# Opening of a two-layer graph kernel: two weight chunks in plain fp32, mixing batch by batch, transposes between the batches

## The diff under test

- Weight loads: chunk 1 of the two wvo weights comes before x of pair 0, chunks 2 and 3 before x of pair 1. x of pair 1 goes into buffers of its own and waits for nothing. The gravity weights now go where x of pair 0 was, behind its splits; the language weights come in two halves, with a semaphore each.
- wvo chunk 1 is a plain fp32 product like chunk 0 and runs ahead of the mixing, half of it ahead of the test of the low parts; chunks 2 and 3 stay in three passes.
- The mixing goes batch by batch, and waits for each tile's high and low part by itself. Transposes of h of pair 0 run tile by tile, two ahead of each batch of pair 1's mixing.
- The projection weights are not doubled; the guard of the norms is a quarter and the scale of d2 four times as large to make up for it.
- The first projection takes its chunks as they come. Two of four tiles of h of pair 0 are normalized on VectorE in place of ScalarE; splits are spread anew over VectorE, ScalarE and GpSimd. The exponentials of the gates and the mask of the diagonal are made later.

```diff
-                  diag[:].rearrange("p b j n -> p (b j n)").rearrange("p (c e) -> p c e", e=D)]
+        x1_raw = [k_nm[:].rearrange("p t n -> p (t n)").rearrange("p (j f) -> p j f", f=D),
+                  diag[:].rearrange("p b j n -> p (b j n)").rearrange("p (j f) -> p j f", f=D)]
+        wg_raw = [x_raw[:, 2 * half:2 * half + 2] for half in range(2)]
         wv_s, wo_s, wvo_raw = zl_t, zg_t, y0
...
             sp.dma_start(mask[:], adj.rearrange("(j p) m -> p j m", p=P)).then_inc(adj_loaded, 16)
+            load_wvo(1)
             for t in range(T):
                 sp.dma_start(x_raw[:, t], x_pairs[0][:, t]).then_inc(x0_loaded[t], 16)
-            load_wvo(1)
             sp.dma_start(bias_b[:], bias.broadcast_to([P, D])).then_inc(bias_loaded, 16)
+            for v in range(2, C):
+                load_wvo(v)
+            for b in range(PAIR):
+                sp.dma_start(x1_raw[b], x_pairs[1][:, tiles_of(b)]).then_inc(x1_loaded[b], 16)
+            for half in range(2):
+                cs = slice(2 * half, 2 * half + 2)
+                sp.dma_start(wl_raw[:, cs], w_lang_c[:, cs]).then_inc(wl_loaded[half], 16)
+            for t in range(T):
+                sp.wait_ge(x0_split[t], 1)
+            for half in range(2):
+                sp.dma_start(wg_raw[half], w_grav_c[:, 2 * half:2 * half + 2]).then_inc(wg_loaded, 16)
             sp.dma_start(scal[:, 0:1], gate.broadcast_to([P, 1])).then_inc(gates_loaded, 16)
             sp.dma_start(scal[:, 1:2], log_sigma.broadcast_to([P, 1])).then_inc(gates_loaded, 16)
-            for v in range(2, C):
-                load_wvo(v)
-            sp.wait_ge(x0_split_even, PAIR)
-            sp.wait_ge(x0_split_odd, PAIR)
-            for b in range(PAIR):
-                sp.dma_start(x_raw[:, tiles_of(b)], x_pairs[1][:, tiles_of(b)]).then_inc(x1_loaded[b], 16)
-            sp.dma_start(wl_raw[:], w_lang_c).then_inc(wl_loaded, 16)
-            for half in range(2):
-                sp.dma_start(wg_raw[half], w_grav_c[:, 2 * half:2 * half + 2]).then_inc(wg_loaded, 16)
...
-            for t in (0, 2):
-                pool.wait_ge(x0_hi, t + 1)
-                lo(x_s[1][:, t], x_raw[:, t], x_s[0][:, t]).then_inc(x0_split_even, 1)
-            pool.wait_ge(mix_made, 1)
-            nc.gpsimd.affine_select(out=mask[:], in_=mask[:], compare_op=ALU.not_equal, fill=0.0, base=0,
-                                    pattern=[[P, J], [-1, N]], channel_multiplier=1).then_inc(mask_made, 1)
-            pool.wait_ge(wvo_in_hi, 3)
+            pool.wait_ge(x0_hi, 1)
+            lo(x_s[1][:, 0], x_raw[:, 0], x_s[0][:, 0]).then_inc(x0_split[0], 1)
+            pool.wait_ge(wvo_in_hi, 1)
             lo(wv_s[1][:, 2], wv_raw[:, 2], wv_s[0][:, 2]).then_inc(wv_lo[2], 1)
-            pool.wait_ge(wvo_in_hi, 4)
+            pool.wait_ge(wvo_in_hi, 2)
             lo(wo_s[1][:, 2], wo_raw[:, 2], wo_s[0][:, 2]).then_inc(wo_lo[2], 1)
             norm_factors(0, 0, 0, 2)
-            pool.wait_ge(wvo_in_hi, 5)
-            lo(wv_s[1][:, 3], wv_raw[:, 3], wv_s[0][:, 3]).then_inc(wv_lo[3], 1)
+            pool.wait_ge(wvo_in_hi, 4)
+            lo(wo_s[1][:, 3], wo_raw[:, 3], wo_s[0][:, 3]).then_inc(wo_lo[3], 1)
+            x1_lo(0)
             norm_factors(0, 1, 2, T)
-            pool.wait_ge(x1_hi, 1)
-            lo(x_s[1][:, tiles_of(0)], x_raw[:, tiles_of(0)], x_s[0][:, tiles_of(0)]).then_inc(x1_split, 1)
+            x1_lo(3)
+            for c in (1, 2):
+                pool.wait_ge(wl_hi[c], 1)
+                lo(wl_s[1][:, c], wl_raw[:, c], wl_s[0][:, c]).then_inc(wl_split[c], 1)
...
+            pool.wait_ge(mix_made, 1)
+            nc.gpsimd.affine_select(out=mask[:], in_=mask[:], compare_op=ALU.not_equal, fill=0.0, base=0,
+                                    pattern=[[P, J], [-1, N]], channel_multiplier=1).then_inc(mask_made, 1)
...
+            def x1_his(b):
+                act.wait_ge(x1_loaded[b], 16)
+                for j in range(J):
+                    hi(x_s[0][:, J * b + j], x1_raw[b][:, j]).then_inc(x1_hi, 1)
+
+            def save_wvo(c):
+                act.wait_ge(wvo_ready, c + 1)
+                act.wait_ge(wv_lo[C - 1], 1)
+                nc.scalar.copy(wvo_raw[:, c], bank[WVO[c]][:]).then_inc(wvo_saved, 1)
...
-            for v in range(1, C):
+            for v in range(2, C):
                 act.wait_ge(wvo_loaded[v], 32)
                 hi(wv_s[0][:, v], wv_raw[:, v]).then_inc(wvo_in_hi, 1)
                 hi(wo_s[0][:, v], wo_raw[:, v]).then_inc(wvo_in_hi, 1)
-            act.wait_ge(gates_loaded, 32)
-            nc.scalar.activation(scal[:, 2:3], scal[:, 0:1], ACT.Exp, scale=-1.0).then_inc(gates_exp, 1)
-            nc.scalar.activation(scal[:, 3:4], scal[:, 1:2], ACT.Exp).then_inc(gates_exp, 1)
             act.wait_ge(mix_ready, T)
-            for b in range(PAIR):
-                act.wait_ge(x1_loaded[b], 16)
-                hi(x_s[0][:, tiles_of(b)], x_raw[:, tiles_of(b)]).then_inc(x1_hi, 1)
-            for t in (0, 1):
-                normalize(0, 1, 0, t, h[0], mixed).then_inc(h_ready, 1)
-            for t in (2, 3):
-                normalize(0, 2, 0, t, h[0], mixed).then_inc(h_ready, 1)
-            for c in range(C):
-                act.wait_ge(wvo_ready, c + 1)
-                act.wait_ge(wv_lo[C - 1], 1)
-                nc.scalar.copy(wvo_raw[:, c], bank[WVO[c]][:]).then_inc(wvo_saved, 1)
+            x1_his(0)
+            normalize(0, 1, 0, 0, h[0], mixed).then_inc(h0_ready[0], 1)
+            x1_his(1)
+            save_wvo(0)
+            save_wvo(1)
+            normalize(0, 2, 0, 2, h[0], mixed).then_inc(h0_ready[2], 1)
+            save_wvo(2)
+            save_wvo(3)
+            act.wait_ge(wl_loaded[0], 16)
+            hi(wl_s[0][:, 1], wl_raw[:, 1]).then_inc(wl_hi[1], 1)
             ht_his(0)
             act.wait_ge(wg_loaded, 32)
             for half in range(2):
-                nc.scalar.activation(wg_raw[half], wg_raw[half], ACT.Identity, scale=2.0).then_inc(wg_doubled, 1)
-            for half in range(2):
-                act.wait_ge(wg_doubled, half + 1)
                 hi(wg_s[0][:, 2 * half:2 * half + 2], wg_raw[half]).then_inc(wg_hi, 1)
             for c in range(C):
                 act.wait_ge(wvo_saved, c + 1)
                 hi(wvo_s[0][:, c], wvo_raw[:, c]).then_inc(wvo_hi, 1)
+            act.wait_ge(gates_loaded, 32)
+            nc.scalar.activation(scal[:, 2:3], scal[:, 0:1], ACT.Exp, scale=-1.0).then_inc(gates_exp, 1)
+            nc.scalar.activation(scal[:, 3:4], scal[:, 1:2], ACT.Exp).then_inc(gates_exp, 1)
...
-                    dve.wait_ge(h_ready, t + 1)
+                    dve.wait_ge(h0_ready[t], 1)
...
-            def mix_outs(k):
-                for t in range(T):
+            def mix_outs(k, b):
+                for t in (J * b, J * b + 1):
                     mix_sum(k, t)
-                    if t:
-                        tile_mean(0, k, t - 1)
+                for t in (J * b, J * b + 1):
                     tile_stats(0, k, t, mixed, mix_out)
-                tile_mean(0, k, T - 1)
+                for t in (J * b, J * b + 1):
+                    tile_mean(0, k, t)
+
+            def h0_of(t, done):
+                dve.wait_ge(lns[0]["rstd_made"], done)
+                nc.vector.tensor_scalar(h[0][:, t], mixed[:, t], ln[0]["mv"][:, t, 0:1], ln[0]["rstd"][:, t:t + 1],
+                                        ALU.subtract, ALU.mult).then_inc(h0_ready[t], 1)
...
 
...
-                nc.vector.tensor_scalar(guarded[:], norm2[:, 0, :], EPS * EPS, None, ALU.max).then_inc(r_guarded, 1)
+                nc.vector.tensor_scalar(guarded[:], norm2[:, 0, :], EPS * EPS / 4, None, ALU.max).then_inc(r_guarded, 1)
...
-            x0_lo(1)
             dve.wait_ge(mix_lo_summed, 1)
             nc.vector.reduce_sum(mix_lo_sum[:], bank[LO_SUM][:, 0:J], axis=AX_X).then_inc(mix_lo_known, 1)
-            x0_lo(3)
-            dve.wait_ge(wvo_in_hi, 1)
-            lo(wv_s[1][:, 1], wv_raw[:, 1], wv_s[0][:, 1]).then_inc(wv_lo[1], 1)
-            dve.wait_ge(wvo_in_hi, 2)
-            lo(wo_s[1][:, 1], wo_raw[:, 1], wo_s[0][:, 1]).then_inc(wo_lo[1], 1)
+            for t in range(1, T):
+                x0_lo(t)
             dve.wait_ge(bias_loaded, 16)
-            mix_outs(0)
-            dve.wait_ge(wvo_in_hi, 6)
-            lo(wo_s[1][:, 3], wo_raw[:, 3], wo_s[0][:, 3]).then_inc(wo_lo[3], 1)
-            dve.wait_ge(x1_hi, 2)
-            lo(x_s[1][:, tiles_of(1)], x_raw[:, tiles_of(1)], x_s[0][:, tiles_of(1)]).then_inc(x1_split, 1)
-            dve.wait_ge(wl_loaded, 16)
-            nc.vector.tensor_scalar(wl_s[0][:], wl_raw[:], 2.0, None, ALU.mult).then_inc(wl_hi, 1)
-            dve.wait_ge(wl_hi, 1)
-            nc.vector.scalar_tensor_tensor(wl_s[1][:], wl_raw[:], 2.0, wl_s[0][:].bitcast(F32), ALU.mult,
-                                           ALU.subtract).then_inc(wl_split, 1)
-            ht_los(0)
+            mix_outs(0, 0)
+            dve.wait_ge(wvo_in_hi, 3)
```

(208 more changed lines are left out.)

## The program it belongs to

```python
def layer0(x, adj, bias):                 # mixing
    return einsum('bnf,nm->bmf', x, adj * adj) + bias

def layer1(h, causal, W_lang, W_grav, W_V, W_O, gate_logit, log_sigma):
    z_l, z_g, v = h @ W_lang.T, h @ W_grav.T, h @ W_V.T
    zn  = z_l / max(norm(z_l), 1e-8)
    A_l = relu(zn @ zn.T) * not_eye
    d2  = max(sq + sq.T - 2 z_g @ z_g.T, 0)          # sq: squared norms of z_g
    A_g = exp(-d2 / (2 exp(log_sigma)**2)) * not_eye
    K   = w_l * rownorm(A_l * causal) + (1 - w_l) * rownorm(A_g * causal)   # w_l = sigmoid(gate)
    return (K @ v) @ W_O.T

x = layernorm(x + layer0(x, adj, bias))
x = layernorm(x + layer1(x, adj, ...))               # fp32, eps 1e-5
```

## The kernel as it stood

| what | value |
|---|---|
| three runs, slowest core | 143.16, 145.38, 160.98 us |
| profiled execution, slowest core (5) | span 154.4 us, granted clock 0.831 |
| the same execution, core 3 | span 139.3 us, granted clock 0.986 |
| cores 0 to 3, median | 139.7 us, clock 0.992 |
| TensorE busy, slowest core | 142.5 us (92%) |
| TensorE on core 3, 40 to 120 us | busy 80 of 80 us, granted clock 1.00 |
| idle of TensorE on core 3, 0 to 35 us | 1.1 (start), 3.0 (test of the low parts), 0.4 (behind it), 0.5 (first transposes), 1.0 us (first projection) |
| transfers of core 3, 15 to 25 us | 0.98 of the engines' time, 259 GB/s |
| VectorE, ScalarE, GpSimd busy | 86.6, 60.6, 39.8 us |
| transfers | 9.03 MB, mean 58 GB/s |

### One profiled run, no edit

How to read it: one execution, slowest core, us unless ns; L and a number is a source line. 1 busy time by engine, 2 the same in 40 slices (tenths; PEclk the granted TensorE clock), 3 DMA queues, 4 the chain that set the end, 5 groups by cost and what they waited for, 6 DMA issues and landing times.

```text
span 154.4 us, 1801 instructions; the slowest of 8 cores (139.3 to 154.4 us)
## 1 busy us (share of the span) xinstructions
PE 142.5 (92%) x668; PEld 121.5 (79%) x668; DVE 86.6 (56%) x189; ACT 60.6 (39%) x104; POOL 39.8 (26%) x55
## 2 busy tenths in 40 slices
PE   7829996899999999999999999999999999999950
PEld 7316884888888889998888888888999888888950
DVE  0396998999411222362326167116245789678582
ACT  3152665997119211341233241126125321538520
POOL 2071789319980000200060000000003060013511
PEclk9996999699888888888888888888888888888885
DMA  4896999100000000000000000000000000000193
GB/s 137 220 302 206 250 345 250 61 0 2 0 0 2 4 0 0 0 0 0 0 4 0 0 0 0 0 0 4 0 0 0 0 6 0 2 0 0 51 353 140
DMA packets 5161, 9.03 MB, mean 58 GB/s; under 512 B 672, under 2 KB 928, under 8 KB 5152
## 3 DMA queue, kind: packets, MB, share of 16 engines
q1 hardware_dynamic: 5152, 8.92, 18.9%
HBM read 6.82 MB, written 2.10 MB: 58 GB/s over the span
## 4 chain that ended last, share of the span: by engine, by line
PE 78%; POOL 6%; DMA 5%; SPq 4%; DVE 2%; issue 1%; ACT 1%; POOLq 0%; ACTq 0%
PE bank L770 67%; DMA aff<-w_o_t 5%; PE bank L854 4%; PE bank L820 3%; PE bank L801 3%; POOL zl_t_lo L262 2%; POOL ln_rstd L271 2%; SPq L234 1%; SPq L228 1%; POOL ln_nmr L273 1%; POOL zg_t_lo L262 1%; SPq L229 1%; PE bank L848 1%; DVE last_stats L613 1%; ACT h L343 1%
## 5 line engine op out<-in xcount | busy, mean ns | idle before, releaser
L279 POOL TENSOR_TENSOR r_l<-guarded,minus_half 128x4 f32<-128x4 f32 x2 | 2.0, 1006 | 54.4 <-DVE guarded L541 54.4
L488 DVE SCALAR_TENSOR_TENSOR zg_t_lo<-zg_t_hi,bank 128x512 fp32r<-128x512 f32 x8 | 5.5, 688 | 18.1 <-ACT zg_t_hi L354 18.1
L485 DVE TENSOR_TENSOR v_lo<-bank,v_hi 128x512 fp32r<-128x512 f32 (+1 forms) x9 | 5.7, 629 | 13.2 <-ACT v_hi L338 13.2
L338 ACT ACTIVATE v_hi<-bank 128x512 fp32r<-128x512 f32 (+1 forms) x9 | 5.0, 550 | 19.9 <-PE bank L770 19.9
L488 DVE SCALAR_TENSOR_TENSOR zl_t_lo<-zl_t_hi,bank 128x512 fp32r<-128x512 f32 x8 | 5.5, 684 | 12.4 <-ACT zl_t_hi L354 12.4
L354 ACT ACTIVATE zl_t_hi<-bank 128x512 fp32r<-128x512 f32 x8 | 4.8, 598 | 16.6 <-PE bank L770 16.6
L354 ACT ACTIVATE zg_t_hi<-bank 128x512 fp32r<-128x512 f32 x8 | 4.8, 595 | 16.1 <-PE bank L770 16.1
L770 PE MATMUL bank<-zg_t_hi 128*128 128x256 f32 x32 | 8.7, 306 | 0.0
L770 PE MATMUL bank<-zl_t_lo,zl_t_hi 128*128 128x256 f32 x32 | 8.6, 304 | 0.0
L770 PE MATMUL bank<-zg_t_lo,zg_t_hi 128*128 128x256 f32 x32 | 8.6, 305 | 0.0
L770 PE MATMUL bank<-zl_t_hi 128*128 128x256 f32 x32 | 8.6, 304 | 0.0
(11 more groups left out here) (153 smaller groups left out, 425.0 us busy)
## 6 DMA issues: line engine op xcount, KB each, us to landing
y<-w_v SPq DMA_DIRECT2D x4, 256.0 KB, 7.1
aff<-w_o_t SPq DMA_DIRECT2D x4, 256.0 KB, 7.6
x_raw<-x SPq DMA_DIRECT2D x4, 256.0 KB, 6.0
x_raw<-x SPq DMA_DIRECT2D x2, 512.0 KB, 8.0
h<-w_lang_t SPq DMA_DIRECT2D x1, 1024.0 KB, 10.8
out<-y SPq DMA_DIRECT2D x1, 1024.0 KB, 4.8
out<-mixed SPq DMA_DIRECT2D x4, 256.0 KB, 3.0
k_nm<-w_grav_t SPq DMA_DIRECT2D x1, 512.0 KB, 12.6
```

The lines of the kernel that those rows point to most:

```text
L338: return nc.scalar.activation(dst, src, ACT.Identity)
L485: return nc.vector.tensor_tensor(dst, src, hi_part.bitcast(F32), ALU.subtract)
L488: return nc.vector.scalar_tensor_tensor(dst, hi_part.bitcast(F32), -2.0, double, ALU.mult, ALU.add)
```

## Forecast, written ahead of the run

TensorE was taken to bound the kernel once the first projection begins. That start 3.9 us earlier, less 0.4 us for waiting passes, gave 143.2 - 3.5 = 139.7 us; stated as 139.9 us, range 138.0 to 143.0.

## Measured

Run time went down by 2.6%.

The new kernel took 138.94 us in its profiled execution and 138.86 in the next undisturbed one; the kernel before took 143.16, 143.57 and 145.38. The ratio is 0.9739, 95% interval 0.9687 to 0.9791: faster by 2.6% (the quotient of the two lowest times, 0.970, lies in it).

A forecast was written before the change was run, and what follows sets the result against it.

The forecast's parts named there:

- the filled gap: Ahead of the mixing: half of the plain weight chunk runs inside TensorE's 3.0 us idle at the low-part test.
- the shorter work: Behind the mixing: three weight chunks (17.84 to 26.1 us) become two, the last out of TensorE at about 23.4 us.
- What bounds the opening: Before the first projection (33.23 us): the time changes by what TensorE gives up there; projection begun at 29.3 us, 3.9 us earlier.
- Transfers: Loads of the last weight chunk (18.58 us) and second x's second half (22.66 us): dense transfers, so hardly moved up.
- Metering: First projection, metered chunk by chunk by the splits: 0.4 us taken off the gain for passes that wait.
- The rival: Opening: h late, new TensorE gaps halve the clock; no gain, 143.5 us or more; chance of over 2% slower 0.05.

## Looking back

### Why the prediction was right in its number and not in its reasons

**The main cause is the order, not the supplies.** On the median core the change is worth 3.7 us where both kernels ran beside each other (span 140.1 to 136.4). With the new order and both old supplies (chunk 1 in three passes behind the mixing, second x held until the first is split) the median span was 137.0 us, so order gives 3.1 us of these 3.7 us. Order here is all but the two supplies: turns of transposes and mixing, mixing batch by batch, the metered projection, the splits spread anew and the undoubled weights. Both new supplies in the old order gave 140.0 against 140.1: nothing. The largest piece of the order is that transposes of h and mixing take turns: with the transposes put together again, the rest being new, the median span was 139.1 us, 2.5 us longer than the 136.6 us of the new kernel, and the kernel took 141.57 to 142.49 us.

**The number.** Forecast were 139.9 us and 3.9 us off the start of the first projection; measured were 138.9 us and 3.3 us (33.23 to 29.92 us on core 3). That the sum came near is in part luck: it took its gain from the filled gap and the shorter work, which bring nothing by themselves, gave taking turns no price, and left out the slowest core.

**What bounds the opening.** The prediction said that TensorE's work and its gaps ahead of the first projection set the time. That projection did move from 33.23 to 29.92 us on core 3 (29.3 forecast), and the 3.1 us by which core 0 was earlier at the gravity projection (44.94 to 41.88 us) were still there at its last matmul (133.94 to 130.88 us). That part held. But within the opening the chain that makes h was the limit of the old order, mixing, sums, norm factors on GpSimd, normalization: TensorE stood 1.6 to 3.6 us for it on seven of eight cores; in the new kernel it stands 0.7 to 1.1 us.

**The filled gap.** The prediction gave credit for half a plain chunk inside the 3.0 us gap, in which TensorE stands for the test of the low parts, and for one chunk fewer behind the mixing. This step failed. The plain chunk alone, put into the kernel before, gave 143.57 and 144.91 us (the kernel before beside it: 143.57) and left the median span at 140.5 us: TensorE came earlier to the transposes and waited there longer, up to 3.2 us. The error came from reading one core: on core 3 the gap was 3.0 us and the wait for h 0.5 us, on core 0 they were 1.5 and 2.2.

**Transfers.** The prediction said that the last weight chunk and the second half of the second x are hardly moved up by an earlier issue, since transfers are dense. They were dense from 15 us on, but from 12 to 14 us the engines of core 3 were busy 0.40 of their time at 77 GB/s; with the second x issued at once it was 1.03 and 289 GB/s, and its second half was split 1.0 us earlier. With the load held back in the new kernel its halves were split 2.9 and 2.7 us later than in it; yet the median core lost about 0.2 us, no more than chance, and three cores of 44 over 2 us. So the step was wrong on the bytes and nearly right on their worth for a typical core.

**Metering.** The prediction took 0.4 us off for passes of the first projection that wait for their chunk; it was 0.7 us (3.41 us for twelve passes against 2.72).

**The rival.** The way to the slower side was a late h and a clock brought down by new gaps. Neither came with the change: the wait for h is 0.7 to 1.1 us on the eight cores and the granted clock 1.00 from 10 to 40 us on all eight. The clock did fall when the transposes were put together in the new kernel: after 2.58 us of standing the granted clock of core 3 was 0.75 in the stretch of 25 to 30 us, and the work behind took 6.03 us in place of 4.71. Only five of eight cores lost clock this way; on core 6, which stood 2.69 us and kept a clock of 1.00, the same work took 4.59 us. So by itself turn-taking saves 0.9 us from the first transposes to the second projection (11.03 us on core 6 against 10.11 us on core 3 of the new kernel): 1.6 us of wait, less 0.7 us given back in metering. The 1.5 us more on core 3 (12.49 us) are nearly all clock.

**The rest of the gain is in the slowest core.** The time is that of the slowest of eight, and the longest spans of its undisturbed executions before were 140.7 to 147.7 us about medians of 140.1 and 140.5, those after at most 137.5 about 136.6. Here the supplies pay, once the order is new: with chunk 1 put back into three passes behind the mixing the longest span was 139.6 us and the kernel took 140.41 us at the median, since the wait for the low-part test, which ends a chain that begins with the arrival of the adjacency, was 1.1 us on one core and 4.8 us on another, and the clock fell to 0.58 and 0.73 behind the latter; with the second x held back, and the language weights behind it, the longest was 140.2 us and three of four times lay at 141.2 to 141.9 us. In the old order the same two supplies did not bring the cores together: 5 of 16 lay above 143 us, which stays unexplained.

**One late core of before, read closely.** GpSimd on core 6 of the kernel before, whose transposes stood 3.6 us for h:

```profile
start us, us, engine line op out<-in xcount [idle before <-releaser]
...
23.71 1.05 POOL L269 TENSOR_SCALAR ln_nmean<-ln_mv 128x2 f32<-128x2 f32 x1
24.84 1.73 POOL L271 TENSOR_TENSOR ln_rstd<-ln_veps,minus_half 128x2 f32<-128x2 f32 x1
26.65 2.27 POOL L273 TENSOR_TENSOR ln_nmr<-ln_nmean,ln_rstd 128x2 f32<-128x2 f32 x1
...
```

VectorE on the same core:

```profile
...
25.31 1.23 DVE L656 TENSOR_SCALAR wl_hi<-h 128x2048 fp32r<-128x2048 f32 x1 [0.64 <-DMA h<-w_lang_t]
26.57 2.29 DVE L658 SCALAR_TENSOR_TENSOR wl_lo<-h,wl_hi 128x2048 fp32r<-128x2048 f32 x1
...
```

GpSimd on core 3 of the new kernel, the same factor:

```profile
...
26.05 0.19 POOL L279 TENSOR_TENSOR ln_nmr<-ln_nmean,ln_rstd 128x2 f32<-128x2 f32 x1
...
```

A multiplication of 2 columns that took 0.19 us on core 3 of the new kernel took 2.27 us and ended at 28.92 us, 0.06 us after VectorE's pass over the language weights. The Trainium skill, page "SBUF — State Buffer", section "Who interferes with whom", says that a VectorE instruction with two inputs in SBUF and a GpSimd instruction that reads SBUF exclude each other for the whole instruction, whoever starts first; these two rows agree. In the new kernel VectorE waits for GpSimd's factors (0.92 us ahead of its own h tile on core 3) before it starts on the second half of the language weights, and takes two tiles of h from mean and factor directly. This factor took 0.61 to 2.27 us on six of eight cores of the kernel before, and 0.19 us on all eight of the new one. That this is what keeps late cores away was not isolated: with each of VectorE's two passes over the language weights cut into four in the kernel before, the median did not move (140.3 us against 140.1), but the factor still took 0.66 to 1.26 us on five of eight cores, and late cores are too rare to count.

How the 0.6 us or so of order that turn-taking does not explain (3.1 less 2.5 us, an estimate, since the two were measured with different supplies) is shared among metering, undoubled weights and the spread of splits was not tried part by part.

### What to carry to other kernels

- A wait of TensorE is worth what it costs only if no later wait absorbs it: fill the last one that binds first. Here 3 us of filled gap were worth nothing until the wait for h, 16 us further on, was broken up, and then 0.6 us on the median core and some 2 us on the slowest. A long wait that can't be removed should have independent matmuls put between its halves.
- Read the waits of all cores before a sum is made from one. When the metric is the slowest core, gaps that differ from core to core (arrivals, above all) are a term of their own.

### What the runs showed of the hardware that was not expected

- The length of a stand does not tell by itself if the clock falls behind it. With the transposes together, 2.58 us without matmuls on core 3 were followed by transposes at half pace, 1.62 us for eight (27.91 to 29.53 us) against 0.85, while core 6 stood 2.69 us and took 0.85 us (26.36 to 27.21 us). With the plain chunk alone in the kernel before, 1.99 us on core 7 were followed by 3.33 us for 16 transposes, and 3.15 us on core 5 by 1.73 us at a granted clock of 1.00.
- Eight cores that run one program differ at the same wait by 3 to 4 us: the low-part test cost 1.1 to 4.8 us in one execution of the new kernel without its early plain chunk.
- Small GpSimd instructions can take ten times their usual time beside a wide VectorE instruction (2.27 us for 0.19), and VectorE's own take longer beside GpSimd's: a subtraction of 128x512 took 0.68 us on core 3 of the new kernel; with the second x held back it took 2.38 us on core 7, beside GpSimd's pass over the gravity weights.
